# A four-stage residual block on one core: the front with mixing weights applied in 32x32 tiles, one PSUM bank per projection, the rotation done inside PSUM, and key clearing shared with GpSimd

**Trace summary.** One profiled execution on the slowest core, in us unless ns is written; L12 is line 12 of the kernel. 1 busy time (PEld: TensorE's weight loads), 2 busy tenths in 40 slices (PEclk: granted clock), 3 DMA queues, 4 the chain that ended last, 5 costly groups with the idle time before them and its releaser, 6 DMA issues.

```text
span 171.9 us, 4171 instructions
## 1 busy us (share of the span) xinstructions
PE 138.8 (81%) x1600; PEld 102.8 (60%) x1600; DVE 109.0 (63%) x366; ACT 90.8 (53%) x262; POOL 61.0 (35%) x101
## 2 busy tenths in 40 slices
PE   0195696697999439995998568999999999999773
PEld 0195675474888335663655336767676767676652
DVE  0864969998199999999700474565656565656111
ACT  0000099059468043444456998958585858586300
POOL 2477750830089960000000165433333333335000
PEclk9999999659999975999999999999999999999999
DMA  3993699999630000001100000001010000010110
GB/s 80 276 316 83 154 269 336 236 261 211 149 73 0 0 4 0 0 0 20 41 0 4 2 0 6 4 0 36 0 34 6 31 4 34 0 34 1 33 34 31
DMA packets 9951, 12.05 MB, mean 70 GB/s; under 512 B 5548, under 2 KB 8716, under 8 KB 9228
## 3 DMA queue, kind: packets, MB, share of 16 engines
q0 software_dynamic: 1056, 5.90, 12.5%
q1 hardware_dynamic: 8312, 5.39, 11.7%
q10 hardware_dynamic: 564, 0.49, 1.0%
HBM read 9.29 MB, written 1.05 MB: 60 GB/s over the span
## 4 chain that ended last, share of the span: by engine, by line
PE 54%; DVE 25%; issue 6%; DMA 4%; ACT 4%; ACTq 4%; POOL 1%; DVEq 0%
PE bank L955 7%; PE bank L978 6%; PE bank L989 5%; PE bank L1002 5%; PE bank L1017 5%; DMA KT<-in_block_table 4%; PE bank L964 4%; ACTq L344 4%; PE bank L872 3%; PE bank L1009 3%; PE bank L942 3%; ACT KT L501 2%; PE bank L884 2%; DVE ss L713 2%; PE bank L1019 2%
## 5 line engine op out<-in xcount | busy, mean ns | idle before, releaser
L421 POOL TENSOR_SCALAR kz<-kz,rinv 128x176 f32<-128x176 f32 x64 | 25.7, 414 | 70.5 <-DVE rinv L769 70.5
L522 ACT ACTIVATE kz<-kz,nmax 128x176 f32<-128x176 f32 x64 | 27.8, 434 | 14.2 <-DVE nmax L794 14.0
L794 DVE CUSTOM_DVE_ANT_0 kz<-bank,masks 128x176 f32<-128x176 f32 x64 | 19.0, 334 | 22.9 <-PE bank L955 22.9
L415 POOL TENSOR_TENSOR kz<-vraw,keep 112x512 f32<-112x512 f32 (+1 forms) x12 | 15.0, 1285 | 12.1 <-DVE keep L695 12.1
L955 PE MATMUL bank<-KT,kraw 32*64 32x176 f32 x256 | 16.9, 333 | 2.1 <-ACT KT L501 1.5
L507 ACT ACTIVATE kraw<-bank 88x1024 f32<-88x1024 f32 x16 | 16.2, 1010 | 3.6 <-PE bank L978 3.6
L835 PE MATMUL bank<-w_sb,VT 128*128 128x32 f32 x32 | 7.0, 401 | 7.8 <-DVE VT L562 7.8
L872 PE MATMUL bank<-xs,kz 128*128 128x256 f32 x32 | 10.6, 488 | 2.9 <-DVE xs L635 2.8
L948 PE MATMUL bank<-OH,new 64*128 64x352 f32 x64 | 12.9, 526 | 0.0
L441 ACT ACT_TABLE_LOAD x1 | 1.3, 1283 | 21.4 <-PE bank L851 21.4
L942 PE MATMUL bank<-cb,kz 112*128 112x112 f32 (+1 forms) x48 | 7.4, 317 | 5.9 <-POOL kz L415 5.2
(11 more groups left out here) (155 smaller groups left out, 295.5 us busy)
## 6 DMA issues: line engine op xcount, KB each, us to landing
masks<-tile_masks SPq DMA_DIRECT2D x16, 88.0 KB, 2.7
xs<-in_x SPq DMA_DIRECT2D x2, 512.0 KB, 6.1
out_dram<-xs SPq DMA_DIRECT2D x8, 128.0 KB, 1.7
wqkvT<-in_wqkvT SPq DMA_DIRECT2D x1, 512.0 KB, 7.9
cb<-in_const_b SPq DMA_DIRECT2D x1, 280.0 KB, 6.8
w3T<-in_w3T SPq DMA_DIRECT2D x1, 256.0 KB, 6.8
kraw<-in_woT SPq DMA_DIRECT2D x1, 256.0 KB, 2.6
KT<-in_block_table ACTq DMA_DIRECT2D x2, 64.2 KB
```

Of the source, the lines that this page charges most:

```text
L415: pool.tensor_tensor(dst[:, g, :, :], raw[:, g, :, :], flags[:, g, :, :], ALU.mult).then_inc(g_zv, 1)
L421: pool.tensor_scalar(P[:, b % NP, g, :], P[:, b % NP, g, :], rinv[:, b, g:g + 1], 1.0, ALU.mult, ALU.mult).then_inc(g_norm, 1)
L522: nc.scalar.activation(P[:, b % NP, g, :], P[:, b % NP, g, :], ACT.Exp, bias=nmax[:, b, g:g + 1], scale=-1.0, accum_out=rsum[:, b, g:g + 1 ...
L794: V.tensor_tensor_reduce(P[:, b % NP, g, :], bank[S_BANK[(2 * b + g) % 3]][:, 0:NKEY], masks[:, b, :], 1.0, BIG, ALU.add, ALU.min, nmax[:, ...
```

**Starting point.**

| What | Value |
|---|---|
| median of three runs | 175.07 us |
| the profiled execution, and the span of its trace | 173.69 us, 171.9 us |
| PE busy | 138.8 us, 81% of the span |
| DVE busy | 109.0 us, 63% |
| ACT busy | 90.8 us, 53% |
| POOL busy | 61.0 us, 35% |
| moved by DMA | 12.05 MB |

**Reference program.**

```
x += w0[i0[b]].T @ x[b] + side[i0[b]]          # weights 8 x 32 x 32, picked per batch; mixes the 32 tokens
x += w1[i1[b]].T @ x[b]                        # the same with 200 x 32 x 32 weights
x += attention(x)                              # below
x += x @ W.T + s[i3[b]] * (x @ A[i3[b]].T) @ B[i3[b]].T    # 8 adapters of rank 16
```

**Modification.** The result is the same. In the order of the program:

- **Loads.** SP takes over the table rows of the third read tile and, further back, those of the writers; x goes behind them. Each read tile has a semaphore of its own. The side weights are loaded once, not four times. `w3T` and the adapters wait until the value rows are there.
- **Indices.** The three read look-ups on DVE come before the pick masks. The column codes (`tok`) come before the writers' indices. GpSimd does the mask's midpoints and the rotation tables.
- **Mixing.** PE picks all eight tiles' weights into one bank. `add_identity` adds the identity to the weights, so that the product already holds x, and each tile is four 32x32 products at their own tile position. ACT, not DVE, copies the first mix out with the bias; DVE's `add_mix1` is a copy. PE runs the first mix before it spreads the block numbers; DVE computes the angles before it copies the second mix.
- **Projections.** Queries of two tiles share one bank, keys another, four banks each; values come last, into two banks. Nothing is copied out of the query and key banks. DVE reads them there, writes the cosine product and the sum back in place, and the last product to `qr` and `new`. ACT computes `kept`, `keep` and the masks.
- **Write tiles.** GpSimd clears the values, then two of three key tiles; DVE clears the third after the whole rotation. Value tiles go in groups of two over four banks. Every second key tile is copied out by DVE (`v_t1`), ahead of `w3T` and the adapter mask.

```diff
@@ SP
             sp.dma_start(vec_i[:, :, :], index_rows.partition_broadcast(128)).then_inc(s_vec, 16)
             sp.dma_start(ca[:, :], const_a).then_inc(s_ca, 16)
+            seen_rows(sp, 2, 0, range(20, 21), 7)
+            seen_rows(sp, 2, 7, range(21, 32), NSLOT)
             sp.dma_start(w0_sb[:, :, :], w0.rearrange("(k s) c d -> (s c) k d", k=2)).then_inc(s_w0, 16)
...
+            sp.wait_ge(s_v[RT - 1], 16)
             sp.dma_start(w3T[:, :, :], w3T_in).then_inc(s_w3, 16)
...
@@ GpSimd
-            pool.wait_ge(v_keep, RT)
-            pool.wait_ge(p_l1, 4)
...
+            pool.wait_ge(a_keep, RT)
             for j in range(RT):
                 pool.wait_ge(s_v[j], 16)
                 dst, raw, flags = clear_args(vz, vraw, j)
                 for g in range(G):
                     pool.tensor_tensor(dst[:, g, :, :], raw[:, g, :, :], flags[:, g, :, :], ALU.mult).then_inc(g_zv, 1)
+            pool.wait_ge(g_zv, G * RT)
+            for j in range(NKP):
+                pool.wait_ge(s_k[j], 16)
+                dst, raw, flags = clear_args(kzc, kraw, j)
+                for g in range(G):
+                    cleared = pool.tensor_tensor(dst[:, g, :, :], raw[:, g, :, :], flags[:, g, :, :], ALU.mult)
+                cleared.then_inc(g_zk, 1)
@@ ACT
+            for n in range(NT):
+                act.wait_ge(p_l0, n // 2 + 1)
+                nc.scalar.activation(xs[:, n, :], bank[L0_BANK[n // 2 % 2]][:, 256 * (n % 2):256 * (n % 2) + 256],
+                                     ACT.Identity, bias=bias[:, n:n + 1]).then_inc(a_x1, 1)
...
+            squares(1)
+            root(0)
+            act.wait_ge(g_mid, 1)
             for n in range(NT):
-                if n >= 4 and n % 2 == 0:
...
+                nc.scalar.activation(tile_masks[:, n, :], B_("distance"), ACT.Square, bias=mid[:, 3, n:n + 1])\
+                    .then_inc(a_dist, 1)
+            act.wait_ge(a_dist, NT)
+            for h in range(2):
+                half_tiles = tile_masks[:, 4 * h:4 * h + 4, :]
+                nc.scalar.activation(half_tiles, half_tiles, ACT.Relu, bias=edge[:, 0:1], scale=STEEP)\
+                    .then_inc(a_mask, 1)
+            root(1)
+            squares(2)
@@ DVE
+            def add_identity(m):
+                if m == 0:
+                    dve.wait_ge(p_pick, 1)
+                else:
+                    dve.wait_ge(s_g1, 16 * NT)
+                picked = bank[PICK_BANK][:, 0:256].rearrange("p (n d) -> p n d", n=NT) if m == 0 else wg[:, m, :, :]
+                V.tensor_tensor(wg[:, m, :, :], picked,
+                                A_("same_channel").unsqueeze(1).broadcast_to([128, NT, 32]), ALU.add).then_inc(v_wg, 1)
...
+                flat_q, flat_k = bank[ZQ_BANK[m]][:, :], bank[ZK_BANK[m]][:, 0:256]
...
+                for f, table in enumerate((rope_s, rope_c)):
+                    rq, rk = ((rb[:, 0:16, :].rearrange("p (n h) d -> p n h d", n=2),
+                               rb[:, 16:24, :].rearrange("p (n h) d -> p n h d", n=2)), (zq, zk))[f]
+                    V.tensor_tensor(rq, zq, table[:, t, :].unsqueeze(2).broadcast_to([128, 2, H, HD]), ALU.mult)
+                    rotated = V.tensor_tensor(rk, zk, table[:, u, :].unsqueeze(2).broadcast_to([128, 2, G, HD]), ALU.mult)
...
+            for k in range(BLK + 1, NT1, 2):
+                dve.wait_ge(p_t1, k + 1)
+                V.tensor_copy(t1_dst(k), t1_src(k)).then_inc(v_t1, 1)
@@ PE
+            def tiles(out, weights, rows, **kw):
+                for b in range(BT):
+                    q = slice(32 * b, 32 * b + 32)
+                    last = M(out[q], weights[q], rows[q], start=True, stop=True, tile_position=(32 * b, 32 * b), **kw)
+                return last
...
+            def project_pair(m):
+                for n in (2 * m, 2 * m + 1):
+                    for c in range(2):
+                        M(bank[ZQ_BANK[m]][:, 256 * (n % 2):256 * (n % 2) + 256], x2T[:, n, c, :], wqkvT[:, c, 0:256],
+                          start=(c == 0), stop=(c == 1))
...
+            pe.wait_ge(a_zv, 2)
+            pe.wait_ge(v_rope, 4)
+            pe.wait_ge(g_zv, G * RT)
+            for k in range(0, BLK, 2):
+                if k >= 4:
+                    wait_emptied(pe, k - 3)
+                write_group(k, 2)
+
+            wait_emptied(pe, BLK - 1)
+            for k in range(BLK, NT1, 4):
+                queries((k - BLK) // 2)
+                queries((k - BLK) // 2 + 1)
+                if k == BLK:
+                    pe.wait_ge(v_rope, NT)
+                    pe.wait_ge(g_zk, NKP)
+                    pe.wait_ge(v_zk, RT - NKP)
+                else:
+                    wait_emptied(pe, k - 3)
+                write_group(k, 4)
```

**Effect.** New time over old: 0.9597, so faster.

The changed kernel takes 168.09 us (median of 4 runs, 168.06 to 168.19) against 175.77 (173.81 to 176.63): ratio 0.9597, 95% interval 0.9552 to 0.9641, so 4.0% faster. The profiled execution took 168.12 us with a span of 166.2. The forecast was 161.6: 12.1 us less than the shown execution of before (173.69), of which 5.6 came (7.7 by the medians). Most of its steps came about as forecast, but not the first mix.

What follows compares the result with a forecast made beforehand. The attention loop, unedited, was taken to wait on a chain of key tiles, key clears, value clears and front. Starting it at 83.6 instead of 95.71 saves 12.1 us: 171.88 - 12.1 + 1.8 = 161.6 us; range 157 to 168.5.

Steps and rivals of the forecast that it cites:

- Mix 0: First mix on PE: starts at 19.0 us, its four groups end at 20.7, 22.4, 24.1 and 25.3.
- Pick, table rows: Front: table rows there by 8 us, pick masks from 10.1 to 12.5, PE's picked weights at 18.3.
- The table rows land no earlier: Rival, front: masks only after 14.93 us instead of 8, 6.9 us later, 168.5 us; chance 0.08.
- The lower clock through the mixes: Rival, PE's mixes: lower clock holds, second mix ends 35.4, 5.6 us later, 167.2 us; chance 0.22.
- Clears and rotation: GpSimd clears 1.05 us each from 42.2; DVE's rotation 5.1 us a pair, last pair done at 64.8.
- GpSimd and DVE still take turns: Rival, rotation and clears: pairs at 9.8 us, clears at 1.23, 7.8 us late, 169.4 us; chance 0.08.
- writes to PSUM are dear: Slower case, rotation: DVE's 36 instructions touching PSUM cost more, 191 us at contention's price; chance 0.03.
- The 120 against 58 cycles: Skill's fixed charge for PSUM sources in DVE's rotation: an estimated 2.3 us more, sum 162.8; not adopted.
- Value tiles: Value write tiles: start at 55.4 us, 1.45 us per two tiles, 11.6 in all, to 67.0.
- Key tiles: Key write tiles before the attention loop: 14.8 us instead of 15.45, loop starting at 83.6.
- The base: Starting time of the sum: the profiled execution's 173.69 us, not the three runs' median of 175.07.

Runs made afterwards that it cites:

- e9: The kernel before the change, unedited, in one more profiled execution: span 174.7 us.
- e10: Changed kernel with value and key rows loaded by six plain SP DMAs from fixed rows instead of GpSimd's gathers: 162.06 us, span 160.3.
- e14: The changed kernel, unedited, run again on another experiment's chip: median 167.77 us, ratio 0.9572 to before.
- e13: Changed kernel with value gathers beneath PE's picking, key gathers after the second mix, w3T and mask additions before DVE's key copies: 165.21 us, ratio 0.9358.

**Why the prediction was wrong, by its steps.**

- **Mix 0 is the step that failed**: "the groups end at 20.7, 22.4, 24.1 and 25.3", with ACT's copies right behind them. The products took what was said, but they were announced up to 4.7 us late. The sum had GpSimd's gathers at nothing because the one trace it was read from showed nothing; e9 shows that this trace was no rule, and e10 that with other means of loading the sum holds: 160.3 of span against 159.8, though an early start and value tiles priced too short cancel in it. The rivals had three reasons for a late front or middle, and not this one. So a wait of about five of the missing 6.3 us had no term in the sum. Why the shown execution was spared, and what links GpSimd's issuing to PE's semaphores, is open.
- **Pick, table rows**: right (the forecast in brackets). Masks at 9.75 (10.1), picking over at 18.13 (18.3), though announced at 19.27 only. "The table rows land no earlier" is out.
- **The lower clock through the mixes** (a rival): half right for another reason. In after the first mix took 3.64 us for 32 rows before the stop and as much behind it, the pace of the lower level; in e10, with the same 32x32 products and no stop, the 64 rows took 5.86 instead of 7.28 and the second mix behind them ran at the upper level (3.90), so the shape does not keep the clock down.
- **Clears and rotation**: right. 1.01 us a clear (1.05), multiplies at 680 to 690 ns beside GpSimd (0.7), the last pair done 5.2 later than forecast behind a front 5 later. "GpSimd and DVE still take turns" and "writes to PSUM are dear" are out: the products written into PSUM took 688 ns, those written to SBUF 680, and 687 with no operand in PSUM. The 120 against 58 cycles of the Trainium skill's "VectorE: DVE Perf Modes" (TRN2 errata) do not show in these rows either.
- **Value tiles**: 11.6 was mis-sized, 14.05 came. 12.50 of it is the tiles at full clock (a pair is 0.76 + 0.79, not 1.45), the rest the stretch at the lower clock, for which the sum had no term; why it comes in some executions only is open.
- **Key tiles**: direction right, 14.0 instead of 14.8 (15.45 before).
- **The base**: the sum went against 173.69 us, less than any of the four runs of before timed beside after (173.81 to 176.63); from e9's span of 174.7 after saves 8.5 us of span, from the shown one 5.7.

**What to carry to other kernels.**

Before a forecast is summed against one profiled execution, look at the spread of the runs, and profile a second one: the kernel before, whose runs scatter over 2.8 us, had a stall that its shown trace did not have. In a timeline of this kernel, idle time whose releaser reads "remote" although the engine waits for a neighbour's semaphore was a stall of its own; look at what GpSimd issues at that time, and move its gathers to where few wait for PE. Compare executions by the starts of their stages, and look at the granted clock before a difference of spans is put down to an edit: a stretch at the lower level was worth 1.5 us in the value tiles.

**What was not expected of the hardware.**

While GpSimd issues indirect DMAs, semaphores of PE came up to 5.7 us behind their products (first group of e14: over at 20.78, announced at 26.51), in 14 of the 15 traces in which GpSimd issued the value and key gathers; DVE's own chains kept their pace in the same stretch (L705 to L724: 4.92 us in after, 4.91 in e10). The last late one comes free 2.2 to 3.4 us behind the start of the last of these six gathers (in e13 1.1 us behind the last one of second weights). The trace's list of semaphore updates has gaps, too: 18 of 50 of one of DVE's chains are missing in after, 14 of them ahead of 15.1 us, when only the second weights were being gathered. e10 lacks 10 of these 50, none behind 15.2 us, and there no product is late. So a gap does not mean a late product. The first trace of before has no gap on any engine, the other fifteen traces all have some: it differs from e9 in its record as well as in its late products. The Trainium skill's "NOTIFIC — the notification-queue block", section 7.1, says that the block which takes such records in holds its producers back when its inside is full; no run here shows whether that is the cause. Whether the late announcements come without a trace is not known either: no run was made without one.
